# Attention: stacked fp16 halves moved through DRAM scratch in 18 transfers an image, with new orders of work

**Profiler page.** One profiled execution on the slowest core, in us unless ns is written; L12 is line 12 of the kernel. 1 busy time (PEld: TensorE's weight loads), 2 busy tenths in 40 slices (PEclk: granted clock), 3 DMA queues, 4 the chain that ended last, 5 costly groups with the idle time before them and its releaser, 6 DMA issues. The chain is left out here.

```text
span 3735.4 us, 69847 instructions
## 1 busy us (share of the span) xinstructions
PE 2976.3 (80%) x25566; PEld 1936.1 (52%) x25566; DVE 2080.1 (56%) x4698; ACT 1625.2 (44%) x2834; POOL 830.2 (22%) x568
## 2 busy tenths in 40 slices
PE   2688788787887887887888878878477775999997
PEld 1455555454555554554555555545244443666665
DVE  2355555555555555555555555555477764555554
ACT  1244444444444444444444444444466552444443
POOL 2010000100100100100001001000044463666666
PEclk8666666666666666666666666665599897999999
DMA  1111211111111111111111111111344424555554
GB/s 56 40 39 41 48 41 41 46 42 41 47 42 42 46 42 48 41 41 47 42 41 46 43 43 44 42 29 26 106 147 155 138 96 117 81 80 84 80 80 49
DMA packets 296082, 224.19 MB, mean 60 GB/s; under 512 B 202982, under 2 KB 274349, under 8 KB 294430
## 3 DMA queue, kind: packets, MB, share of 16 engines
q1 hardware_dynamic: 253326, 176.71, 18.0%
q0 software_dynamic: 42432, 43.02, 7.6%
HBM read 98.43 MB, written 66.75 MB: 44 GB/s over the span
## 5 line engine op out<-in xcount | busy, mean ns | idle before, releaser
L539 ACT ACTIVATE probs<-score 99x788 f32<-99x788 f32 x768 | 627.9, 828 | 628.0 <-PE score L379 619.3
L639 DVE TENSOR_REDUCE mx<-score 99x4 f16<-99x788 f32 x384 | 374.9, 977 | 576.9 <-PE score L379 576.9
L328 POOL CAST xh<-xt 128x1182 f16<-128x1182 f32 x64 | 75.9, 1186 | 2163.6 <-DMA xt<-in_xT 2126.1
L394 PE MATMUL pv<-probs,va 99*32 99x197 f32 x6144 | 554.9, 458 | 1.4 <-DVE probs L673 1.3
L379 PE MATMUL score<-rT,lT 48*99 48x197 f16 x1536 | 218.1, 382 | 403.9 <-DMA rT<-fl 401.6
L673 DVE SCALAR_TENSOR_TENSOR probs<-score,probs 99x788 f32<-99x788 f32 x384 | 373.6, 974 | 152.3 <-ACT probs L539 150.2
L1372 POOL DMA_INDIRECT out<-ysb,xg x228 | 388.1, 1702 | 224.6 <-DMA out<-ysb,xg 126.3
L379 PE MATMUL score<-lT,rT 48*99 48x197 f16 (+1 forms) x3072 | 356.8, 318 | 74.9 <-DVE mx L639 45.3
L746 PE MATMUL GU_ro<-xsT_ro,wi 128*128 128x512 f16 x1710 | 389.5, 381 | 1.3 <-ACT xsT_ro L797 1.3
L379 PEld LDWEIGHTS score<-rT,lT 48*99 48x99 f16 x1536 | 104.6, 182 | 522.2 <-DMA rT<-fl 415.8
L379 PEld LDWEIGHTS score<-lT,rT 48*99 48x99 f16 (+1 forms) x3072 | 177.9, 151 | 280.1 <-issue 236.2
(11 more groups left out here) (172 smaller groups left out, 5426.5 us busy)
## 6 DMA issues: line engine op xcount, KB each, us to landing
xt<-in_xT SPq DMA_DIRECT2D x64, 591.0 KB, 3.9
xg<-dispatched SPq DMA_DIRECT2D x57, 402.0 KB, 3.1
wi<-in_w_in SPq DMA_DIRECT2D x9, 1920.0 KB, 8.3
lT<-fh SPq DMA_DIRECT2D x768, 18.5 KB, 1.9
rT<-fh SPq DMA_DIRECT2D x768, 18.5 KB, 1.9
acc<-h_scratch SPq DMA_DIRECT2D x25, 384.0 KB, 3.8
out<-acc SPq DMA_DIRECT2D x25, 384.0 KB, 2.9
lT<-fh SPq DMA_DIRECT2D x256, 36.9 KB, 2.0
```

Of the source, the lines that this page charges most:

```text
L394: last = pe.matmul(pv[b][QUAD * q:QUAD * (q + 1), 0:SEQ], va[i][:, kt, 4 * gp + q, :], probs[k][:, j, gg * SEQ:(gg + 1) * SEQ], start=(kt ...
L539: ins = act.activation(probs[probr.slot(job)][:, :, :], score_view(scores.slot(score_job)), ACT.Exp, scale=ATT_SCALE if s[:2] == "at" else ...
L639: scores.freed(dve.tensor_reduce(dst, score_view(scores.slot(src)) .rearrange("p j (g n) -> p j g n", g=2), AX.X, ALU.max, negate=True), src)
```

**Starting point.**

| quantity | value |
|---|---|
| median time of 3 runs | 3722.48 us (3715.35 to 3724.2) |
| the profiled execution, time and span | 3737.37 us, 3735.4 us |
| PE, PEld busy | 2976.3 us (80%), 1936.1 us (52%) |
| DVE, ACT, POOL busy | 2080.1 us (56%), 1625.2 us (44%), 830.2 us (22%) |
| mean granted TensorE clock | 0.737 |
| DMA | 224.19 MB in 296082 packets, of them 202982 under 512 B |
| transfers `lT<-fh` and `rT<-fh` of 18.5 KB | 768 each, 1.9 us from issue to landing |

**Computes.**

```python
h = tok(x)                                   # patches @ W + b, class token, + pos_table
n = layernorm(h)
q, k, v = split(n @ qkv_w.T + qkv_b)         # 12 heads of 16
a = softmax(q @ k.T * 16 ** -0.5) @ v
p = a @ proj_w.T + proj_b
s = p / max(norm(p, per head), 1e-12)
sim = s @ s.T * 10.0
sim = softmax(where(sim < 0, -inf, sim))
h = h + (sim @ v) @ proj_w.T + proj_b
h = h + moe_swiglu(layernorm(h))             # routed top 2 of 8, and shared
```

**Modification.** The halves that are to be stacked are written to scratch in DRAM, each half twice, and read back in the stacked layout: for queries and keys 2 + 2 writes and 4 reads, for the normalized tokens 3 + 3 writes and 4 reads. The rows of the weights are put into another order on the host so that each part is a contiguous block, and the projection before the similarity takes its own copy of the weights. The normalized tokens are transposed as fp32 and split into halves from PSUM, instead of being split first and transposed as fp16. `fh`, `fl` and the new `sh`, `sl` are rings of 3. All four task lists are new, with other places and lags. Left out of the diff below are the names of semaphores, the waits that follow from these, and the memsets of the column of padding.

```diff
-XR, IMAGES, PROBS, AHEAD = 3, 6, 4, 3
+XR, HALVES, IMAGES, PROBS, AHEAD = 3, 3, 6, 4, 3
 
 PE_ORDER = (
-    "siv5:5 ats3:3 atv4:3 DSp:6 rm4:2 V:2 rm1:2 XT:1 atv2:3 rm0:2 ats0:3 atv3:3 ats1:3 rm5:2 SS:4 rm3:2 "
-    "atv5:3 rm2:2 sis2:5 sis3:5 atv0:3 FT:6 MT:2 atv1:3 sis0:5 siv2:5 QK:1 siv3:5 DAp:3 FN:6 sis1:5 PT:3 "
-    "sis4:4 tok sis5:4 PR:3 ats2:2 siv0:5 siv1:5 siv4:4 ats4:2 ats5:2")
+    "ats1:3 atv4:3 ats2:3 atv5:3 rm3:2 rm0:2 V:2 DSp:6 sis4:5 SS:4 XT:1 atv0:3 ats3:3 atv1:3 rm1:2 atv2:3 "
+    "rm2:2 sis5:5 sis2:5 atv3:3 FT:6 rm5:2 rm4:2 siv4:5 DAp:3 QK:1 MT:2 sis3:5 FN:6 siv5:5 PT:3 sis0:4 tok "
+    "sis1:4 PR:3 siv2:5 ats4:2 siv3:5 ats5:2 siv0:4 ats0:2 siv1:4")
 ACT_ORDER = (
-    "XH:1 SE:4 atp1:3 atp2:3 si2:5 si3:5 FH:6 atp0:3 si0:5 ME:2 QH:1 sip1:5 si1:5 PH:3 si4:4 si5:4 PSQ:3 "
-    "at2:2 sip0:5 at4:2 at5:2 sip2:4 at3:2 XN SH:3 VE:1 at0:2 at1:2")
+    "VE:2 atp2:3 si4:5 SH:4 XH:1 at3:3 atp0:3 si5:5 si2:5 atp1:3 FH:6 QH:1 ME:2 si3:5 PH:3 sip2:5 si0:4 si1:4 "
+    "PSQ:3 at4:2 sip1:5 at5:2 at0:2 at1:2 at2:2 sip0:4 XN")
 DVE_ORDER = (
-    "rx3:2 rx2:2 XL:1 sm2:5 sm3:5 FL:6 sm0:5 QL:1 DA:3 FO:6 sm1:5 PL:3 sm4:4 H BN sm5:4 VR:3 RS:3 SNM:3 DS:5 "
-    "rx4:1 rx1:1 rx0:1 SL:3 rx5:1")
+    "sm3:6 PL:4 sm0:5 H:1 sm1:5 BN:1 VR:4 RS:4 rx3:2 rx0:2 SNM:4 DS:6 sm4:5 SL:4 rx1:2 rx2:2 XL:1 sm5:5 sm2:5 "
+    "rx5:2 rx4:2 FL:6 DA:3 QL:1 FO:6")
 SP_ORDER = (
-    "dsn:5 dmx:3 dqh:2 dql:2 stp:7 ldx:-2")
+    "rqk:2 ldx:-2 wsh:4 wsl:4 rsn:4 wqh:1 wql:1 dmx:2 stp:6")
...
-        fh = [sb(f"fh{i}", [128, 3, SP], F16) for i in range(IMAGES)]
-        fl = [sb(f"fl{i}", [128, 3, SP], F16) for i in range(IMAGES)]
+        fh = [sb(f"fh{k}", [128, 3, SP], F16) for k in range(HALVES)]
+        fl = [sb(f"fl{k}", [128, 3, SP], F16) for k in range(HALVES)]
+        sh = [sb(f"sh{k}", [DC, 2, SP], F16) for k in range(HALVES)]
+        sl = [sb(f"sl{k}", [DC, 2, SP], F16) for k in range(HALVES)]
+        qk_d = [nc.dram_tensor(f"qk_scratch{i}", (SLOT, 4, 2, 3 * SP), F16, kind="Internal").ap() for i in range(IMAGES)]
+        sn_d = [nc.dram_tensor(f"sn_scratch{i}", (2 * HD, 4, 3, 2 * SP), F16, kind="Internal").ap() for i in range(IMAGES)]
...
-            def restack(dst, row, i, src, block, rows, groups_at, done):
-                sp.dma_start(dst[i][row:row + rows, groups_at, 0:SEQ],
-                             src[i][block:block + rows, :, 0:SEQ]).then_inc(done[i], 16)
+            def write(dst, tile, done):
+
+                rows, parts = dst.shape[0], dst.shape[2]
+                for part in range(parts):
+                    src = tile[rows * part:rows * part + rows, :, :].rearrange("p a n -> p (a n)")
+                    sp.dma_start(dst[:, :, part, :], src.unsqueeze(1).broadcast_to([rows, 2, src.shape[1]]))\
+                      .then_inc(done, 16)
+
+            def read(tile, x, src, done):
+                sp.dma_start(tile[SLOT * x:SLOT * x + 3 * HD, :, :].rearrange("p g n -> p (g n)"), src)\
+                  .then_inc(done, 16)
 
             def do(s, m, i, job):
                 if s == "ldx":
                     if m >= XR:
                         sp.wait_ge(x_split, m - XR + 1)
                     sp.dma_start(xt[m % XR][:, :, :], xT[m, :, :, :]).then_inc(x_in[m % XR], 16)
-                elif s == "dqh":
+                elif s == "wqh":
                     sp.wait_ge(hi_qk, m + 1)
-                    for q in range(4):
-                        slot, at = SLOT * (q % 2), slice(3 * (q // 2), 3 * (q // 2) + 3)
-                        restack(lT, slot, i, fh, HD * q, HD, at, restacked)
-                        restack(lT, slot + HD, i, fh, HD * q, HD, at, restacked)
-                        restack(rT, slot, i, fh, 64 + HD * q, HD, at, restacked)
-                        restack(rT, slot + 2 * HD, i, fh, 64 + HD * q, HD, at, restacked)
-                elif s == "dql":
+                    write(qk_d[i][:, 1:3], fh[m % HALVES], qk_out[m % HALVES])
+                elif s == "wql":
                     scores.wait_freed(sp, ("QK", m))
-                    for q in range(4):
-                        slot, at = SLOT * (q % 2), slice(3 * (q // 2), 3 * (q // 2) + 3)
-                        restack(lT, slot + 2 * HD, i, fl, HD * q, HD, at, restacked)
-                        restack(rT, slot + HD, i, fl, 64 + HD * q, HD, at, restacked)
+                    write(qk_d[i][:, 0:4:3], fl[m % HALVES], qk_out[m % HALVES])
+                elif s == "rqk":
+                    sp.wait_ge(qk_out[m % HALVES], 64 * (m // HALVES + 1))
+                    rows = qk_d[i].rearrange("(w x r) k b n -> w x k r (b n)", w=2, x=2)
+                    for x in range(2):
+                        read(lT[i], x, rows[0, x, 1:4], restacked[i])
+                        read(rT[i], x, rows[1, x, 0:3], restacked[i])
                 elif s == "dmx":
                     banks.wait_freed(sp, ("MT", m))
                     for x in range(2):
                         row = SLOT * x + 3 * HD
                         sp.dma_start(lT[i][row:row + 1, :, 0:SEQ],
                                      mxT[i][NG * x:NG * x + NG, 0:SEQ]).then_inc(max_in[i], 16)
-                elif s == "dsn":
+                elif s == "wsh":
+                    sp.wait_ge(hi_T["S"], m + 1)
+                    write(sn_d[i][:, 1:3], sh[m % HALVES], sn_out[m % HALVES])
+                elif s == "wsl":
                     banks.wait_freed(sp, ("SS", m))
-                    for q in range(4):
-                        slot, at = SLOT * (q % 2), slice(q // 2, NG, 2)
-                        restack(lT, slot, i, fh, 2 * HD * q, HD, at, sn_in)
-                        restack(lT, slot + HD, i, fh, 2 * HD * q, 2 * HD, at, sn_in)
-                        restack(rT, slot, i, fh, 2 * HD * q, 2 * HD, at, sn_in)
-                        restack(rT, slot + 2 * HD, i, fh, 2 * HD * q, HD, at, sn_in)
+                    write(sn_d[i][:, 0:4:3], sl[m % HALVES], sn_out[m % HALVES])
+                elif s == "rsn":
+                    sp.wait_ge(sn_out[m % HALVES], 96 * (m // HALVES + 1))
+                    rows = sn_d[i].rearrange("(x r) k g n -> x k r (g n)", x=2)
+                    for x in range(2):
+                        read(lT[i], x, rows[x, 1:4], sn_in[i])
+                        read(rT[i], x, rows[x, 0:3], sn_in[i])
...
-                    pe.wait_ge(lo_sn, m + 1)
+                    pe.wait_ge(sn_done, m + 1)
                     for t in range(2):
-                        src = st[i][:, t, :, :].rearrange("p (g x) s -> p g (x s)", g=3)
-                        for g in range(3):
-                            last = pe.transpose(stack_view(bank[banks.slot(job)])[:, g, cols(t)], src[:, g, :],
-                                                eye16[0:TR, 0:TR])
+                        for c in range(2):
+                            last = pe.transpose(xT_view(bank[banks.slot(job)])[:, c, cols(t)],
+                                                sn[m % 2][:, t, c * DC:(c + 1) * DC], eye32[0:TR, 0:TR])
...
+                    lo = 0 if s == "PR" else D
                     for t in range(2):
-                        last = product(tok_view(bank[banks.slot(job)])[:, t, :], wp, i, t, 0, D)
+                        last = product(tok_view(bank[banks.slot(job)])[:, t, :], wp, i, t, lo, lo + D)
...
                 elif s == "QH":
                     scores.wait_full(act, ("QK", m))
-                    act.activation(fh[i][:, :, 0:SEQ], qk_view(scores.slot(("QK", m))), ACT.Copy).then_inc(hi_qk, 1)
+                    if m >= HALVES:
+                        act.wait_ge(qk_out[m % HALVES], 64 * (m // HALVES))
+                    act.activation(fh[m % HALVES][:, :, 0:SEQ], qk_view(scores.slot(("QK", m))), ACT.Copy).then_inc(hi_qk, 1)
...
-                elif s == "SE":
+                elif s == "SH":
                     banks.wait_full(act, ("SS", m))
-                    banks.freed(act.activation(fh[i][:, :, 0:SEQ],
-                                               stack_view(bank[banks.slot(("SS", m))])[:, :, 0:SEQ],
-                                               ACT.Copy), ("SS", m))
+                    if m >= HALVES:
+                        act.wait_ge(sn_out[m % HALVES], 96 * (m // HALVES))
+                    act.activation(sh[m % HALVES][:, :, 0:SEQ], xT_view(bank[banks.slot(("SS", m))]), ACT.Copy)\
+                       .then_inc(hi_T["S"], 1)
...
-                        act.wait_ge(lo_sn, m - 1)
+                        banks.wait_full(act, ("SS", m - 2))
...
-                elif s == "SH":
-                    act.wait_ge(sn_done, m + 1)
-                    act.activation(st[i][:, :, :, 0:HD],
-                                   sn[m % 2][:, :, :].rearrange("p t (h d) -> p t h d", h=HEADS),
-                                   ACT.Copy).then_inc(hi_sn, 1)
...
                 elif s == "QL":
+                    k = m % HALVES
                     dve.wait_ge(hi_qk, m + 1)
```

(45 more changed lines are left out.)

**Effect.** Change in run time: -11.1%.

The changed kernel takes 3305.16 us (3303.15 to 3320.64, 4 runs) against 3722.95 us; the ratio is 0.8891 with a 95% interval of 0.8861 to 0.892. A ratio here leaves out an execution that is over 1.5% slower than the fastest of the same kernel. The profiled execution took 3304.51 us.

A forecast was written before the change was run, and what follows sets the result against it. The prediction took one attention loop of serial sync-engine issues as the bound: 14 plus 12.5 plus two landings of some 2 us, 30 us an image, then TensorE near 30. Saving 9.5 us on some 63 images gives 3125 us, between 3000 and 3390.

The forecast's parts named there:

- The loop: Attention stage: 45 sync-engine issues, some 27 us, plus 12.5 us of other steps in series make an image's 39.5 us.
- its 30 us: Attention stage, per image after the change: 30 us fully in series, near 30 us again with TensorE setting the pace.
- The step that was mis-sized: the landing of the reads: DRAM round trip: adds two more landings of some 2 us, estimated from the 1.9 us of the copies.
- a forecast of 24 to 25: TensorE in the attention stage: an image's work is about 24 us at the high clock, 39 at the low one.
- a forecast of 5: TensorE in the attention stage: about 5 us an image lost to score buffers and evacuations, against 1.2 before.
- The step that was only partly right: the clock: TensorE in the attention stage: without the long wait, the high clock (1.00) holds for most of the time.
- The other side: Attention stage: new waits keep the clock at 0.50, TensorE needs 39 us plus 2 of gaps, about 3815 us; slower: 0.07.

**Why the forecast of a large gain was right, and why it lay 180 us too low.**

**The main cause.** The kernel became faster because the sync engine issues 23 transfers an image instead of 45. It issues one after the other at about 0.6 us each, and the issues that count lie between the evacuation of a product and the next product that needs its stacked halves: for queries and keys they took 16.3 us and take 8.1. The DMA engines themselves were no limit: their share was 0.18 in 1000 to 2000 us of the old kernel. TensorE's wait ahead of that product fell from 6.1 to 2.2 us an image. The image went from 39.5 to 32.5 us and the kernel from 3722.95 to 3305.16 us. Put back alone, as 22 idle transfers of 1 KB, the issues bring the time to 3732.41 us: all of the gain is gone, with the new kind of transfer, the new orders and the smaller work of ScalarE and VectorE all still there. That this comes out level with the old kernel is in part chance: TensorE is then idle 8.2 us an image and busy 30.3, where the old kernel had 7.6 and 32.0.

**Where the 7 us of an image went.** TensorE's idle time fell from 7.6 to 4.0 us an image and its busy time from 32.0 to 28.5 us, while the granted clock rose from 0.67 to 0.78. So about half of the gain shows as shorter waits and half as the same work in less time; eight value products take 0.89 us where the granted clock is 0.50 (1.2 GHz) and 0.54 where it is 1.00 (2.4 GHz). No run changed the clock alone, so that the second half is all owed to the clock is likely and not shown.

**The loop was not one plain series.** The forecast put all 45 issues, 27 us, and 12.5 us of other steps into one loop, so that every issue less would count. With only the 16 copies of the normalized tokens moved to GpSimd's queue, the old kernel fell to 3588.53 us, by 2.2 us an image and not by the 10 us that these issues take: most of them had been issued while the queue had nothing for the path from the queries and keys to their first product. So the sum did not describe the loop, and that the image came near its 30 us is in part luck.

**What the new orders do.** The forecast spoke of issues and orders together. Apart, they are not a sum: the transfers in the old orders take 3411.19 us, the new orders with the old copies 4048.04 us, and both 3305.16 us. The orders give another 106 us on top of the transfers. With them the queue no longer waits for the writes of queries and keys before it can issue the reads (3.4 us an image in the old order), but TensorE is idle no less (4.0 us an image, for 3.7 in the old order): the gain shows in its busy time, 28.5 us at a granted clock of 0.78 for 30.7 at 0.73. What in the new orders raised the clock stays open. With 45 issues the new orders cost 318 us: TensorE then waits 10.2 us an image for the row maxima, which stand behind 24 copies in the queue.

**The step that was mis-sized: the landing of the reads.** 3305.16 us lies in the forecast's range of 3000 to 3390 us and 180 us above its 3125. The forecast took 2 us for the landing of a transfer, from the 1.9 us of the old copies. The writes of queries and keys do land in 2.5 to 2.6 us, but their reads take 6.9 us from the last issue to the product that they release. Such reads, when they move alone, have the DMA engines at a share of 18.6%, close to 3 of 16, and here they share the engines with the load of a later image. With the rows stacked in another order, so that a read's source has 16 as its outermost dimension, a read landed in 2.9 us, the wait for the reads nearly vanished (152.0 to 7.2 us in 1000, matmuls and weight loads together) and the kernel took 3108.61 us with 30.5 us an image. That this is close to the forecast 3125 and 30 is in part luck, since two errors offset each other: TensorE is busy 27.5 us an image there, for a forecast of 24 to 25, and idle 3.0, for a forecast of 5. The Trainium skill, in "DMA: Bandwidth & Descriptors", section "Why a DMA increments its semaphore by 16 and not by 1", says that a DMA is spread over the largest number of engines up to 16 that divides the slowest dimension of both its patterns. By that rule a source of 3 blocks of 16 rows, written to 48 partitions, gets 3 engines, and the trace agrees with its share of 18.6%.

**The step that was only partly right: the clock.** The forecast had TensorE at the high clock (1.00, 2.4 GHz) for most of the time, so 24 to 25 us of work and 5 us lost. The granted clock rose from 0.67 to 0.78, TensorE is busy 28.5 us an image and idle 4.0. With the wait for the reads nearly gone it is 0.83. The wait for the reads is one place behind which the clock stands at 0.50 (1.2 GHz). The longer low stretch of the image follows the row-maximum products, where TensorE is busy only 1.39 to 1.53 of 2 us, waiting for VectorE to free a score buffer. The rows show that order in time; no run took those gaps away, so what they cost stays open.

**The other side did not come.** The strongest way to a slower kernel was that new waits keep the clock at 0.50, at 3815 us. New waits came (2.2 us an image for the reads) but are shorter than the one that went (6.1 us), and the clock rose.

**What to carry to other kernels.**

Where one queue issues dozens of small transfers between a product and the next, count the issues on that path, and not all issues of the queue, at their price in the timeline before looking at bytes: a detour through DRAM with more bytes and fewer issues can win. A new order and a new number of transfers are to be judged together, since the order that suits 23 issues can be the worse one for 45. For each transfer on the path, look at the DMA share while it is under way: a share near 3/16 was here the sign of an access pattern with 3 as its outermost dimension, and another order of the rows, which are only summed over, changed that with the same bytes and the same number of transfers.

**What the runs showed of the hardware.**

The issue of a DMA that does nearly nothing is not cheap: 11 transfers of 1 KB, put back into the changed kernel, take 5.42 us of the sync engine, nearly 0.5 us each. The Trainium skill says in "DMA: Bandwidth & Descriptors", section "Issuing engines are not separate DMA queues", that starting DMAs from several engines saves only the sequencer's time, which is usually small beside the transfer. Here it is not small, 0.6 us an issue beside 1.9 us from issue to landing for the old copies, and saving it for 16 issues by moving them to GpSimd's queue gained 133 us.

Reads of the same 111 KB differ by their outermost dimension alone: a DMA share of 18.6% with 3, of 41.9% with 16 over a stretch that the reads did not fill, and a landing 2.9 us after the issue with 16.
